# Experts' shares rounded to 64 slots: 22 blocks of two halves in place of 29 blocks

## What was changed

An expert's share is rounded up to 64 slots. There are 44 halves, two to a block, so 22 blocks, and each half has an expert of its own. A product is now two: rows 0 to 63 of the result use the first half's weights in place, rows 64 to 127 use a copy of the second half's weights. ScalarE makes the copy of w1 and w2 (128 x 1024) and VectorE that of w3 (128 x 512), both into rings of two. VectorE adds the biases of each half by itself. The ring for w1 and w2 lies where the shared expert's weights lay, so the fourth `shared_hidden` moves ahead of the loop. The routing tables are built for halves. The core of the diff:

```diff
-    NB = (2 * B * C - E) // P + E
+    HALF = P // 2
+    NH = (2 * B * C - E) // HALF + E
+    NB = (NH + 1) // 2
+    NH = 2 * NB
...
+        copy12 = [work[:, 1024 * n:1024 * (n + 1)] for n in range(2)]
+        copy3 = [xnT[:, n, D:2 * D] for n in range(2)]
...
# ScalarE
-            for n in range(3):
+            for n in range(4):
                 shared_silu(n)
+            act.wait_ge(s["ew_loaded"], 3 * E * 16)
+            act.wait_ge(s["blocks_ready"], 1)
+
+            def block_copy12(n):
+                e = act.value_load(block_expert[0:1, 2 * n + 1:2 * n + 2], min_val=0, max_val=E - 1)
+                if n >= 2:
+                    act.wait_ge(s["hb_done"], n - 1)
+                act.activation(copy12[n % 2].unsqueeze(1), ew[:, bass.ds(e, 1), 0:1024], ACT.Copy).then_inc(s["copy12_ready"], 1)
...
             for n in range(-3, NB):
                 if n + 3 < NB:
                     block_xT(n + 3)
                 if 0 <= n + 2 < NB:
                     block_silu(n + 2)
                 if 0 <= n + 1 < NB:
                     block_hT(n + 1)
-            shared_silu(3)
+                if n + 3 < NB:
+                    block_copy12(n + 3)
...
# TensorE
             shared_hidden(2)
+            pe.wait_ge(s["hT_ready"], 2)
+            shared_hidden(3)
...
             def block_hidden(n):
                 pe.wait_ge(s["xbT_ready"], n + 1)
                 if n >= 2:
-                    pe.wait_ge(s["hb_summed"], n - 1)
+                    pe.wait_ge(s["hb_summed"], 2 * n - 2)
+                pe.wait_ge(s["copy12_ready"], n + 1)
                 for k in range(KD):
-                    ins = mm(bank[1 + n % 2][:, 0:2 * INTER].unsqueeze(1), xbT[n % 2][:, k, :],
-                             ew[:, bass.ds(experts[n], 1), k * 2 * INTER:(k + 1) * 2 * INTER], k == 0, k == KD - 1)
+                    cols = slice(k * 2 * INTER, (k + 1) * 2 * INTER)
+                    mm(bank[1 + n % 2][0:HALF, 0:2 * INTER].unsqueeze(1), xbT[n % 2][:, k, 0:HALF],
+                       ew[:, bass.ds(experts[n], 1), cols], k == 0, k == KD - 1)
+                    ins = mm(bank[1 + n % 2][HALF:P, 0:2 * INTER], xbT[n % 2][:, k, HALF:P], copy12[n % 2][:, cols],
+                             k == 0, k == KD - 1)
                 ins.then_inc(s["hb_done"], 1)
 
             def block_out(n):
                 pe.wait_ge(s["hbT_ready"], n + 1)
                 if n >= 2:
                     pe.wait_ge(s["yb_ready"], n - 1)
-                mm(bank[3 + n % 2].unsqueeze(1), hbT[n % 2], ew[:, bass.ds(experts[n], 1), 1024:1536], True, True).then_inc(s["yb_done"], 1)
+                pe.wait_ge(s["copy3_ready"], n + 1)
+                mm(bank[3 + n % 2][0:HALF, :].unsqueeze(1), hbT[n % 2][:, 0:HALF],
+                   ew[:, bass.ds(experts[n], 1), 1024:1536], True, True)
+                mm(bank[3 + n % 2][HALF:P, :], hbT[n % 2][:, HALF:P], copy3[n % 2], True, True).then_inc(s["yb_done"], 1)
...
             pe.wait_ge(s["xbT_ready"], NB)
-            shared_hidden(3)
...
# VectorE
+                for a in range(2):
+                    rows = slice(HALF * a, HALF * a + HALF)
+                    dve.tensor_tensor(hb[n % 3][rows].unsqueeze(1), bank[1 + n % 2][rows, 0:2 * INTER].unsqueeze(1),
+                                      b12_bc[rows, bass.ds(experts[2 * n + a], 1), :], ALU.add).then_inc(s["hb_summed"], 1)
...
+            def block_copy3(n):
+                if n >= 2:
+                    dve.wait_ge(s["yb_done"], n - 1)
+                dve.tensor_copy(copy3[n % 2].unsqueeze(1), ew[:, bass.ds(experts[2 * n + 1], 1), 1024:1536]).then_inc(s["copy3_ready"], 1)
```

More of the change, by code:

```diff
@@ L52, in bass_xattn_ffn_layers @@
     TOK = B * R
-    NB = (2 * B * C - E) // P + E
+    HALF = P // 2
+    NH = (2 * B * C - E) // HALF + E
+    NB = (NH + 1) // 2
+    NH = 2 * NB
+    STEPS64 = B * C // HALF
     TOPK = 34
@@ L146, in bass_xattn_ffn_layers @@
         eb3 = sb("eb3", [E + 1, D])
-        route = sb("route", [P, 2 * P + T * E + 7 + NB + 2 + 2 * T])
+        route = sb("route", [P, 2 * P + T * E + STEPS64 + NH + 2 + 2 * T])
         tri = route[:, 0:P]
         reset8 = route[:, P:P + T * E]
[L150 to L155, removed]
+        after_steps = P + T * E + STEPS64
+        steps = route[:, P + T * E:after_steps]
+        half_no = route[:, after_steps:after_steps + NH]
+        block_no = route[:, after_steps:after_steps + NH:2]
+        valid = route[:, after_steps + NH:after_steps + NH + 1]
+        pad_row = route[:, after_steps + NH + 1:after_steps + NH + 2]
+        pos_no = route[:, after_steps + NH + 2:after_steps + NH + 2 + P]
+        token_no = route[:, after_steps + NH + 2 + P:]
         tabs = sb("tabs", [P, 5 * T * E])
@@ L162, in bass_xattn_ffn_layers @@
         x_row = sb("x_row", [P, NB], U32)
-        block_expert = sb("block_expert", [1, NB], I32)
+        block_expert = sb("block_expert", [1, NH], I32)
         rb_bc = sb("rb_bc", [P, 2, E])
@@ L188, in bass_xattn_ffn_layers @@
         lg, lg2 = (t[:, :, :].rearrange("p k c -> p (k c)")[:, 0:T * E].rearrange("p (t e) -> p t e", t=T) for t in sel)
-        tv = sb("tv", [P, T, 4])
-        gm = sb("gm", [P, T, GR])
+        tv, gm = (attA[:, 32 * n:32 * n + 32].rearrange("p (t a) -> p t a", t=T) for n in range(2))
         pair_tables = tabs[:, 0:2 * T * E].rearrange("p (a n) -> p a n", a=2)
@@ L214, in bass_xattn_ffn_layers @@
             fb_done wait_over act_over zeroed bias_loaded x_loaded const_loaded w_loaded tp_done tp_evac
-            xn_stored ew_loaded sh_loaded picked_ready ranks_done slots_ready x_rows_done x_rows_ready y_rows_ready blocks_ready tx_done
+            xn_stored ew_loaded sh_loaded picked_ready ranks_done slots_ready x_rows_done x_rows_ready y_rows_ready blocks_ready copy12_ready copy3_ready tx_done
             xbT_ready hb_done hb_summed hb_silu hb_ready hbT_done hbT_ready yb_done yb_ready combined
@@ L566, in block_silu @@
             def block_silu(n):
-                act.wait_ge(s["hb_summed"], n + 1)
+                act.wait_ge(s["hb_summed"], 2 * n + 2)
                 act.activation(hb[n % 3][:, 0:INTER], hb[n % 3][:, 0:INTER], ACT.Silu).then_inc(s["hb_silu"], 1)
@@ L943, in block_number @@
             def block_number(n):
-                experts.append(pe.value_load(block_expert[0:1, n:n + 1], min_val=0, max_val=E - 1))
+                experts.append(pe.value_load(block_expert[0:1, 2 * n:2 * n + 1], min_val=0, max_val=E - 1))
             for n in range(3):
                 block_number(n)
-            pe.wait_ge(s["hT_ready"], 3)
+            pe.wait_ge(s["hT_ready"], 4)
             for n in range(-3, NB):
@@ L1472, in _ @@
             dve.wait_ge(s["ranks_done"], 1)
[L1473 to L1476, removed]
+            held = bank[7][:, T * E:T * E + E].unsqueeze(2).broadcast_to([P, E, STEPS64])
+            over_step = tabs[:, 0:E * STEPS64].rearrange("p (e n) -> p e n", e=E)
+            n_blocks, to_end, first_row = (tabs[:, 224 + 16 * n:240 + 16 * n] for n in range(3))
+            rt.link(dve.tensor_tensor(over_step, held, steps.unsqueeze(1).broadcast_to([P, E, STEPS64]), ALU.is_gt))
             rt.link(dve.tensor_reduce(n_blocks, over_step, AX.X, ALU.add))
@@ L1479, in _ @@
             rt.link(dve.tensor_tensor(first_row, to_end, n_blocks, ALU.subtract))
-            rt.step(dve.tensor_scalar(to_end, to_end, float(P), None, ALU.mult))
-            rt.link(dve.tensor_scalar(first_row, first_row, float(P), 1.0, ALU.mult, ALU.add))
+            rt.step(dve.tensor_scalar(to_end, to_end, float(HALF), None, ALU.mult))
+            rt.link(dve.tensor_scalar(first_row, first_row, float(HALF), 1.0, ALU.mult, ALU.add))
             rt.link(dve.tensor_tensor(place, bank[7][:, 0:T * E].rearrange("p (t e) -> p t e", t=T), per_tile(first_row), ALU.add))
@@ L1502, in _, with ended_before @@
             dve.sem_inc(s["y_rows_ready"], 1)
[L1503 to L1506, removed]
+            ended = tabs[0:1, 272:272 + NH]
+            rooms = (st[:, :, :, :, :].rearrange("p c k a b -> p (c k a b)"), cpad[:, :, :].rearrange("p a n -> p (a n)"), tabs[:, 0:224])
+            def ended_before(lo, hi, room):
                 past = room[0:1, 0:(hi - lo) * E].rearrange("p (n e) -> p n e", e=E)
@@ L1509, in _ @@
                 rt.link(dve.tensor_tensor(past, to_end[0:1].unsqueeze(1).broadcast_to(shape),
-                                          block_no[0:1, lo:hi].unsqueeze(2).broadcast_to(shape), ALU.is_le))
+                                          half_no[0:1, lo:hi].unsqueeze(2).broadcast_to(shape), ALU.is_le))
                 rt.link(dve.tensor_reduce(ended[:, lo:hi], past, AX.X, ALU.add))
+            ended_before(0, 16, rooms[0])
+            ended_before(16, 30, rooms[1])
+            dve.wait_ge(s["x_rows_done"], 1)
+            dve.tensor_copy(x_row[:, :], bank[7][:, 256:256 + NB]).then_inc(s["x_rows_ready"], 1)
+            ended_before(30, NH, rooms[2])
```

(24 more changed lines are left out.)

## The program it belongs to

```python
# E = 16 experts, DIM 512, INTER 128; each of the 896 tokens goes to K = 2 experts
logits = xt @ router_w + router_b
scores = softmax(logits) + router_bias
... # the best 2 of 4 groups are kept, and of them the best 2 experts
gate = zeros((T, E)).at[arange(T)[:, None], idx].add(vals)
for each expert (w1, b1, w2, b2, w3, b3, ge):
    h = silu(xt @ w1 + b1) * (xt @ w2 + b2)
    y = y + ge[:, None] * (h @ w3 + b3)
z = silu(xt @ sw1 + sb1) * (xt @ sw2 + sb2) @ sw3 + sb3   # shared, inner width 256
x = x + y + z
```

## Where the time went without the edit

| | |
|---|---|
| measured, median of 3 | 954.48 us |
| profiled execution, its time | 961.09 us |
| its span | 959.2 us |
| TensorE busy, whole span | 832.1 us (87%) |
| the loop, 455.33 to 528.93 us (23 turns) | 73.60 us; TensorE busy 73.60, VectorE 30.24, ScalarE 24.68; granted clock 1.00 |
| 48 to 72 us, TensorE busy 16.43 of 24 us | granted clock 0.86 |
| 96 to 144 us, TensorE busy 37.06 of 48 us | granted clock 0.93 |
| 192 to 240 us, TensorE busy 43.04 of 48 us | granted clock 1.00 |

### Its profile

How to read it: one execution, slowest core, us unless ns; L and a number is a source line. 1 busy time by engine, 2 the same in 40 slices (tenths; PEclk the granted TensorE clock), 3 DMA queues, 4 the chain that set the end, 5 groups by cost and what they waited for, 6 DMA issues and landing times.

```text
span 959.2 us, 17793 instructions
## 1 busy us (share of the span) xinstructions
PE 832.1 (87%) x6139; PEld 576.3 (60%) x6139; DVE 539.6 (56%) x1393; ACT 409.6 (43%) x767; POOL 99.9 (10%) x101
## 2 busy tenths in 40 slices
PE   4469688889988668788999997989999999999996
PEld 4468577878877528755777555754454545445452
DVE  2749877999999688372444267233253524425332
ACT  3558677888888411211333212342223333222331
POOL 1010100010101100003232240000000000000000
PEclk9789989999999885588999999999999999999998
DMA  9997999988780099402555378909394663939000
GB/s 200 192 205 144 213 214 210 156 195 198 166 211 10 26 319 271 154 0 78 172 158 165 126 205 203 233 2 216 86 213 106 152 168 89 221 89 235 26 11 10
DMA packets 69573, 144.95 MB, mean 151 GB/s; under 512 B 9647, under 2 KB 27743, under 8 KB 65272
## 3 DMA queue, kind: packets, MB, share of 16 engines
q1 hardware_dynamic: 65928, 132.55, 58.2%
q0 software_dynamic: 3600, 11.80, 4.5%
HBM read 132.80 MB, written 11.53 MB: 150 GB/s over the span
## 4 chain that ended last, share of the span: by engine, by line
PE 60%; DVE 10%; ACT 10%; DMA 8%; issue 8%; SPq 3%; POOL 1%; ACTq 0%; DVEq 0%; POOLq 0%; PEldq 0%
PE bank L682 23%; PE banks L682 16%; PE bank L1014 9%; DMA slots<-in_ctx_dram 8%; ACT hsh L467 5%; PE bank L712 3%; SPq L242 2%; ACT slots L454 2%; PE banks L704 2%; PE bank L915 1%; PE bank L1078 1%; ACT mq L459 1%; DVE wbT L1175 1%; DVE mq L1175 1%; ACT work L622 1%
## 5 line engine op out<-in xcount | busy, mean ns | idle before, releaser
L1014 PEld LDWEIGHTS bank<-ident,slots 125*128 125x128 f32 x768 | 81.5, 141 | 56.0 <-ACT work L622 28.5
L454 ACT ACTIVATE slots<-banks 128x500 f32<-128x500 f32 x144 | 84.4, 592 | 62.9 <-PE banks L704 56.5
L704 PE MATMUL banks<-ident,slots 125*128 125x125 f32 x576 | 89.6, 284 | 24.3 <-DMA slots<-in_ctx_dram 24.3
L467 ACT ACTIVATE hsh<-slots,wbT 128x1500 bf16<-128x1500 f32 x64 | 99.0, 1547 | 0.0
L1014 PE MATMUL bank<-ident,slots 125*128 125x125 f32 x768 | 97.4, 275 | 1.1 <-PEq L1093 1.1
L1601 DVE COPY work<-bank 128x500 f32<-128x500 f32 x96 | 64.8, 677 | 58.2 <-PE bank L1014 54.7
L682 PE MATMUL banks<-work,xnT 128*64 128x500 f32 x384 | 96.0, 599 | 0.0
L712 PE MATMUL bank<-identb,mq 128*128 128x128 bf16 x1152 | 82.0, 222 | 7.0 <-DVE mq L1175 5.9
L622 ACT ACTIVATE work<-bank 128x500 f32<-128x500 f32 x96 | 54.8, 586 | 72.3 <-PE bank L1014 72.3
L682 PE MATMUL bank<-slots,xnT 125*64 125x512 f32 x384 | 84.2, 594 | 0.0
L712 PE MATMUL bank<-identb,wbT 128*128 128x128 bf16 x1152 | 81.7, 222 | 0.7 <-DVE wbT L1175 0.5
(11 more groups left out here) (311 smaller groups left out, 1205.6 us busy)
## 6 DMA issues: line engine op xcount, KB each, us to landing
slots<-in_ctx_dram SPq DMA_DIRECT2D x32, 1344.0 KB
slots<-in_ctx_dram SPq DMA_DIRECT2D x15, 2688.0 KB
slots<-in_L_ffn_ew_dram SPq DMA_DIRECT2D x48, 256.0 KB, 5.6
ys_rows<-xnT SPq DMA_DIRECT2D x29, 256.0 KB, 3.1
slots<-in_ctx_dram SPq DMA_DIRECT2D x32, 156.0 KB
slots<-in_ctx_dram SPq DMA_DIRECT2D x15, 312.0 KB
slots<-in_ctx_dram SPq DMA_DIRECT2D x3, 896.0 KB
work<-in_L_ffn_eb_dram SPq DMA_DIRECT2D x2, 1024.0 KB, 10.7
```

Of the source, the lines that this page charges most:

```text
L454: act.activation(ctxT[p][:, g // SG, (g % SG) * GW:(g % SG + 1) * GW], bank[m % 4][:, 0:GW], ACT.Copy).then_inc(s["tp_evac"], 1)
L467: act.activation(signs, ctxT[p][:, k, :], ACT.Sign, bias=edge[p][:, k:k + 1], scale=1.0, accum_out=past_edge[p][:, k:k + 1]).then_inc(s["p ...
L704: ins = pe.transpose(bank[m % 4][:, q * SP:(q + 1) * SP], slot[p][0:SP, 4 * (g % SG) + q, (g // SG) * P:(g // SG + 1) * P], ident[0:SP, 0:SP])
L1014: ins = pe.transpose(bank[3 + 2 * (e % 2) + a][:, q * SP:(q + 1) * SP], slot[2 * p + a][0:SP, 4 * g + q, k * P:(k + 1) * P], ident[0:SP, 0 ...
```

## Expected

The prediction took the expert loop to be bound by TensorE, then by a chain through ScalarE's copy. It summed 954.5 + 17 (loop) + 4 (around it) + 1 (clock) to about 976 us, 80% range 964 to 998.

## Measured

The kernel now needs 5.9% more time.

The kernel got slower: 1007.93 us (median of 4 runs, 1006.61 to 1011.77) against 955.57 us before (median of 4), ratio 1.059, 95% interval 1.0546 to 1.0634 (the two medians alone give 1.055). The forecast was 976 us with 998 as its upper end, so the direction was right and the size was not.

The account below looks back on a forecast made before the run.

Parts of the forecast that it names:

- a new wait on the chain: Expert loop: ScalarE's copy lies between a turn's last transpose and the next first product, making the turn about 5.0 us.
- the seven blocks saved: Expert loop: seven blocks fewer would save 7 x 3.20 = 22.4 us if a block stayed as it is.
- VectorE's second sum and its copy: Expert loop: VectorE's second sum and its copy fit in the slack; no time was added for them.
- half-width products overlap: Expert loop: products of 64 columns of weights overlap in pairs, as in the attention, 0.22 us each against 0.39 full-width.
- TensorE's own work stays the same: Expert loop: TensorE's own work in a block should stay, despite twice the instructions; a block took 3.20 us.
- the length of the copy: ScalarE's copy in the expert loop: 1024 elements take about 1.1 us, scaled from a 1500-element pass of 1.55 us.
- the turn of 5.0 us at full clock: Expert loop: 3.67 us to the evacuation's end, plus copy and two hand-overs; 22 x 5.0 = 110 us against 93.
- the clock, the larger miss: The less busy TensorE may get a clock of about 0.9, as in stretches 70 to 80% busy: 1 to 2 us.
- a clock of half speed in the loop: Case for the expert loop: TensorE's clock at half speed would give over 1000 us; no chance of its own.
- a copy that overlaps the turn: Strongest opposing case: turn near 3.4 us, loop 75 us, kernel 940 us; faster by over 1% was given 0.07.
- around the loop: Fourth shared product (6.25 us) and first copy delay the first block; about 4 us returns after: 3 to 4 us more.
- The forecast loop: Expert loop: 22 turns of 5.0 us, 110 us, against 29 blocks of 3.2 us, 93 us: 17 us more.

## Looking back

### Why the forecast had the direction and missed the size

**The main cause.** The change put ScalarE's copy of the second expert's weights between the last transpose of one turn of the loop and the first product of the next, on a loop in which TensorE had been busy all the time. TensorE now waits about 2 us in each of 22 turns (1.98 us in most), and in most turns its clock is at half for the work right behind the wait. With nothing altered but the copy issued at the head of ScalarE's turn instead of at its end, the kernel took 940.2 us instead of 1007.9, a turn 3.73 us instead of 6.80 on average, and the clock was 1.00 instead of 0.84. Of these 67.8 us the turn at full clock explains 22 x (5.78 - 3.73) = 45 us and the fallen clock about 20.

**Right: a new wait on the chain, one that outweighs the seven blocks saved.** The forecast read from the order of the instructions that the next first product would wait for a copy made last in ScalarE's turn, and called the change slower for it. Before, a turn was 3.20 us; 29 of them made 93 us. The forecast also said that VectorE's second sum and its copy would fit in the slack: none of TensorE's waits in the loop was ended by VectorE.

**Right: half-width products overlap. Wrong: TensorE's own work stays the same for it.** Pairs on the two halves of the columns start 0.21 us apart for 256 columns. The Trainium skill, "TensorEngine Tiling (Array Packing)", Theoretical Speedup, states a speedup of up to 2x where the small dimension is at most 64; the trace agrees: the first products of a turn are eight such pairs and took 1.88 us up to the transposes, where eight whole-width instructions had taken 1.96. The turn as a whole grew all the same: with whole-width products, the wait kept, it was 5.38 us against 5.78, and with the copy issued early, where TensorE never idles, 3.73 us against 3.20 before. That is 0.4 to 0.5 us of the miss in the turn below.

**Right: the length of the copy.** The forecast scaled a pass over 1500 elements (1.55 us) to about 1.1 us, and it took 1.06. The Trainium skill, "ScalarE: Activation LUTs", What ACT_TABLE_LOAD costs, gives 186 ns + 0.833 ns per element for an ACTIVATE with immediate scale and bias, an estimate of 1.04 us for 1024; the trace agrees.

**Wrong: the turn of 5.0 us at full clock.** It measured 5.78. The forecast had 3.67 us from a turn's first product to the end of the last evacuation, the copy, and 0.2 us for two hand-overs. The evacuation ended 4.12 us after the first product (581.90 + 0.28 - 578.06), about 0.4 us later. The hand-overs were 0.36 us ahead of the copy, where the program has ScalarE load the expert's number and the profile shows nothing that it waits for, and 0.24 us behind it, 0.6 in place of 0.2. With the copy cut to 64 columns 1.18 us of wait were still left. In all 22 x 0.78 = 17 us.

**Wrong: the clock, the larger miss.** The forecast took a clock of about 0.9 from other stretches in which TensorE is 70 to 80% busy, and allowed 1 to 2 us for it. That sum does not follow from its own 0.9: all of TensorE's work is on the chain here, and 22 x 3.20 = 70 us of it at 0.9 would take about 8 us more (an estimate). The loop had 0.84. A turn in which the clock fell takes 7.3 to 7.4 us and not 5.78. Twenty turns took 136.1 us, where 20 x 5.78 = 115.6 would have done at full clock, so the clock cost about 20 us. The run with useless products in the wait, so that TensorE had next to no idle time, kept the clock at 1.00 and took 987.4 us, 20.6 less, 17 to 18 of them by the clock. The Trainium skill, "TensorE: Matmul & The Clock Gate", Part 1, says that the clock is gated to one of two levels by how busy the engine has recently been; the trace agrees: equal pairs of products start 0.21 or 0.43 us apart.

The share of busy time was no guide to the clock. The kernel before had a stretch, 360 to 400 us, with TensorE 75% busy and a clock of 0.54:

```profile
360.00:400.00 40.00, 30.12 (x145) 29.80 (x146) 29.98 (x51) 6.18 (x11) 0.00 (x0) 0.54 0.82 252
```

The changed loop was 70% busy (95.84 of 136.09 us) at 0.84, and the loop with the copy of 64 columns 76% (53.24 of 69.75 us) at 1.00. The share itself grows when the clock falls: 3.80 of 5.78 us in a turn at full clock, 5.36 of 7.34 in the one before it.

The forecast did name a clock of half speed in the loop, which "would give over 1000 us". The time came out there, but the clock was at half only in 13 of 20 turns, and there only for a part of the turn. The forecast gave that case no chance of its own and ended its range at 998 us. It also named 940 us for a copy that overlaps the turn. The early copy measured just that, by luck: the turn was 3.73 us and not the 3.4 it reckoned with.

**Nearly right: around the loop.** The forecast had 3 to 4 us more. The fourth shared product and the first copy cost 7.3 us ahead of the loop (18.0 us from the gather list to the first product, 10.8 before), and the rest of the kernel behind the loop gave 5.6 us back: 1.7 more.

The forecast loop was 17 us longer; it got 53.3 us longer. The two missed terms, about 17 and 20 us, make up the difference.

### What to carry to other kernels

In a software-pipelined loop, the place of a new instruction in its engine's turn can count more than its length: one that only needs old data belongs where the engine waits anyway, ahead of the work that waits for this turn's results. Here moving one 1.06 us copy was worth 68 us, while cutting it to 0.26 us in its old place was worth 36. The move turned a loss of over 5% into a gain of 1.7% (0.9 to 2.5%), of which a part may lie outside the loop. Where a new wait opens on a TensorE that was always busy, price the turn with the clock down behind the wait too: here that was 7.4 us against 5.78.

### What the runs showed of the hardware that was not expected

- With a wait of 1.98 us in a turn of 5.78 us TensorE's clock went to half behind the wait in 13 of 20 turns and was back up before the turn's last transpose, while with a wait of 1.18 us in a turn of 4.98 us it stayed at 1.00 once the loop ran. What lies between these two points was not tried.
- Adding 1.95 us of useless products per turn, in the wait, made the kernel 20.6 us faster.
- What shorter work saves can be lost to the clock: with whole-width products a turn at full clock was 0.40 us shorter, the clock was 0.80 instead of 0.84, and the kernel took 1008.9 us (1003.8 and 1014.0), about the same as with halves (1007.9).
- The shortest copy through ScalarE that was tried, 64 columns, still took 0.26 us, with 0.36 us ahead of it in which the engine waited for nothing that the profile shows.
